# Float16 halves of an image made in the attention loop, and a 7x7 depthwise convolution with 12 matmuls in place of 18 per channel and strip

### Which function is being tuned?

```python
# x: (1, 256, 256, 128) float32
x = x + attention(group_norm(x))        # rows attend along the row: 4 heads of 32, layer norm first
x = x + gated_conv(group_norm(x))
def gated_conv(x):                      # circular 7x7 depthwise filters, per channel
    gate_A = sigmoid(conv(x, gA)); gate_B = sigmoid(conv(x, gB))
    a = A_spatial * gate_A              # A_spatial is zero outside a 7x7 square at the corner
    b = conv(x, kB) * gate_B
    # 8 equal steps of h = sigmoid(-a) * h + sigmoid(a) * (softplus(b) + 1e-6)
    return h @ W_out + b_out
```

### What does the change do?

In the attention loop x1 is made in a scaled form (the residual is multiplied by a power of two `s0`, which the output weights also hold). GpSimd, which already computed x1 minus a mean for the statistics, now also writes its float16 high and low halves, interleaved by 32 channels, and these are stored to the halo layout in place of the float32 x1. The convolution loads the halves as they are; it has no centring, scaling or splitting left. The group norm's scale is multiplied into the taps in the corner stage, and the rest of the mean is added by two extra rows of the side matmul. The side pixels (6 columns of 14 rows, 84 partitions, plus those two rows) are a block of their own, loaded from device memory, and one matmul each for the three products takes all of a block's sides, where three took them before. The taps of a group of 8 channels are loaded by one large DMA with their zeros, and seven smaller ones bring those of the sides and the two rows. Statistics gain a few small operations that find `s0`; setup loses the layout of the taps.

```diff
--- before.py
+++ after.py
@@ -43,12 +43,18 @@
 BH, BW = 8, 16
 assert BH * BW == P
 HB, WB = N // BH, N // BW
-PITCH = BW + 2 * R
+PITCH = 20
 WROWS = BH + 2 * R
-TAPROWS = TAPS * 2 * PITCH
-FLAT = TAPROWS + BW
-XSCALE = 16.0
+FIRST = BW - 1 - R
+FLAT = 2 * WROWS * 2 * PITCH
+FRONT = (BH - 1) * 2 * PITCH
+SIDE_ROWS = 2 * TAPS + BH - 1
+SIDE_COLS = 2 * BW + 2 * 2 * R
+SIDE_FLAT = SIDE_ROWS * SIDE_COLS
+SIDE_PX = 2 * R * WROWS
+SHIFT_ROWS = 2
...
                 s = u % 2
                 for t in range(WT):
                     sp.dma_start(row_of(nat[t], r), x1[s][:, t, :]).then_inc(stored[s], 16)
-                    sp.dma_start(row_of(halo[t], r + BH), x1[s][:, t, :].rearrange("p (q c) -> p q c", c=CCH))\
-                        .then_inc(stored[s], 16)
+
+            def store_halves(r, u):
+                s = u % 2
+                for t in range(WT):
+                    sp.dma_start(row_of(halo[t], r + BH), halves[s][:, t, :, :, :].rearrange("p q a c -> p q (a c)"))\
+                        .then_inc(halves_out[s], 16)
 
             for r in range(2):
                 load(r, r)
@@ -607,15 +635,19 @@
                 if before(i, N - AHEAD - 2):
                     hold(sp, gv_done, i + (AHEAD + 1), sp_passed)
                     load(i + (AHEAD + 2), u + AHEAD + 2)
-                if u >= 1:
+                if u >= 1 and before(i, N + 1):
                     hold(sp, x1_ready, i, sp_passed)
                     store(i - 1, u - 1)
                     if before(i, N - 1):
                         residue(i + 1, u + 1)
-
-            run(sp, step, N + 1)
+                if u >= 3:
+                    hold(sp, low_ready, i - 2, sp_passed)
+                    store_halves(i - 3, u - 3)
+
+            run(sp, step, N + 3)
...
                     dve.wait_ge(stored[s], (r - s) * (8 * STORES))
                     dve.wait_ge(acc_done, r - 1)
-                dve.tensor_tensor(x1[s][:, :, :].rearrange("p t c -> p (t c)"), or_ps[:, 0, :],
-                                  xin[s][:, :, :].rearrange("p t c -> p (t c)"), ALU.add).then_inc(x1_ready, 1)
+                dve.scalar_tensor_tensor(x1[s][:, :, :].rearrange("p t c -> p (t c)"),
+                                         xin[s][:, :, :].rearrange("p t c -> p (t c)"), b["s0"][:, 0:1], or_ps[:, 0, :],
+                                         ALU.mult, ALU.add).then_inc(x1_ready, 1)
 
             for r in range(AHEAD):
...
             def accumulate(r, u):
                 if u >= 1:
                     pool.wait_ge(pool_own, r * 3)
-                pool.tensor_tensor(dev[:, :, :], x1[u % 2][:, :, :], bcast_rows(b["mean0"][:, :], WT), ALU.subtract)\
-                    .then_inc(acc_done, 1)
+                    hold(pool, low_ready, r, pool_passed)
+                pool.tensor_tensor(dev[:, :, :], x1[u % 2][:, :, :], bcast_rows(b["mean0s"][:, :], WT), ALU.subtract)                    .then_inc(acc_done, 1)
                 pool.wait_ge(acc_done, r + 1)
+                parts = dev[:, :, :].rearrange("p t (q c) -> p t q c", c=CCH)
+                if u >= 2:
+                    hold(pool, halves_out[u % 2], (r - u % 2) * (8 * STORES), pool_passed)
+                pool.tensor_copy(halves[u % 2][:, :, :, 0, :], parts).then_inc(high_ready, 1)
+                hold(pool, high_ready, r + 1, pool_passed)
+                pool.tensor_tensor(halves[u % 2][:, :, :, 1, :], parts, halves[u % 2][:, :, :, 0, :], ALU.subtract)\
+                    .then_inc(low_ready, 1)
                 pool.tensor_tensor(sq[:, :, :], dev[:, :, :], dev[:, :, :], ALU.mult).then_inc(pool_own, 1)
                 pool.tensor_tensor(b["acc"][:, 0, :], b["acc"][:, 0, :], flat_dev, ALU.add).then_inc(pool_own, 1)
...
             sq = d["square"]
+            sp.dma_start(d["x1h"][:, 0:BH], d["x1h"][:, N:N + BH]).then_inc(halo_done, 16)
+            sp.dma_start(d["x1h"][:, N + BH:HPAD], d["x1h"][:, BH:2 * BH]).then_inc(halo_done, 16)
             for dst, src, n in ((0, N - R - R, R + R), (R + R, 0, R + R + 1)):
                 for dst2, src2, n2 in ((0, N - R - R, R + R), (R + R, 0, R + R + 1)):
...
 
-            sp.dma_start(d["x1h"][:, 0:BH], d["x1h"][:, N:N + BH]).then_inc(halo_done, 16)
-            sp.dma_start(d["x1h"][:, N + BH:HPAD], d["x1h"][:, BH:2 * BH]).then_inc(halo_done, 16)
+            sp.wait_ge(zeroed, 2)
+            for at0 in (0, FRONT + C * FLAT):
+                sp.dma_start(d["flat"][:, at0:at0 + FRONT], zero[:, :]).then_inc(taps_out, 16)
+            sp.wait_ge(flat_ready, 2)
+            sp.dma_start(d["flat"][0, FRONT:FRONT + C * FLAT].rearrange("(c x) -> c x", x=FLAT),
+                         flat[:, :, :, :, :].rearrange("p a r k u -> p (a r k u)")).then_inc(taps_out, 16)
+            sp.wait_ge(rows_ready, 2)
+            sp.dma_start(d["shift"], offs[:, :, :, :].rearrange("p a r x -> p a (r x)")).then_inc(taps_out, 16)
+            sp.wait_ge(side_ready, 4 * R)
+            sp.dma_start(d["side"], side[:, :, :, :].rearrange("p s r x -> p s (r x)")).then_inc(taps_out, 16)
+            sp.wait_ge(taps_out, 16 * 5)
             sp.wait_ge(halo_done, 32)
+        @block.gpsimd
+        def _(pool):
+            pool.memset(flat[:, :, :, :, :], 0.0).then_inc(zeroed, 1)
+            pool.memset(zero[:, :], 0.0).then_inc(zeroed, 1)
+            pool.memset(offs[:, :, :, :], 0.0).then_inc(zeroed, 1)
+            pool.memset(side[:, :, :, :], 0.0).then_inc(zeroed, 1)
 
         @block.vector
         def _(dve):
...
+            dve.wait_ge(column_done, 1)
+            ch.step(dve.tensor_scalar(column[:, 0:1], cps[:, 0:1], peak[:, 3:4], None, ALU.mult))
+            ch.step(dve.tensor_scalar(taps[:, :, :], b["ktaps"][:, :, :], column[:, 0:1], None, ALU.mult))
+            dve.wait_ge(zeroed, 1)
+            high, low = (flat[:, a, 0:TAPS, :, FIRST:FIRST + TAPS] for a in range(2))
+            tapped = taps[:, :, :].rearrange("p k (t u) -> p t k u", u=TAPS)
+            dve.tensor_copy(high, tapped).then_inc(flat_ready, 1)
+            dve.wait_ge(flat_ready, 1)
+            dve.tensor_tensor(low, tapped, high, ALU.subtract).then_inc(flat_ready, 1)
+
+            ch.step(dve.tensor_reduce(const[:, 1, :], taps[:, :, :], AX.X, ALU.add))
+            ch.step(dve.tensor_scalar(const[:, 0, :], const[:, 1, :], cps[:, 1:2], -1.0 / HALF_TOP, ALU.mult, ALU.mult))
+            ch.step(dve.tensor_copy(const_h[:, 0, :], const[:, 0, :]))
+            ch.step(dve.tensor_tensor(const_h[:, 1, :], const[:, 0, :], const_h[:, 0, :], ALU.subtract))
+            for a in range(SHIFT_ROWS):
+                if a == 0:
+                    dve.wait_ge(zeroed, 3)
+                dve.tensor_copy(offs[:, a, :, :].rearrange("p r (k u) -> p r k u", k=2)[:, :, :, 0:BW], const_h[:, a, :].unsqueeze(1).unsqueeze(3).to_broadcast([C, BH, 2, BW]))\
+                    .then_inc(rows_ready, 1)
+            dve.wait_ge(flat_ready, 2)
+            dve.wait_ge(zeroed, 4)
+            for far in range(2):
+                for m in range(R):
+                    n = R - m if far else m + 1
+                    j = FIRST + (m + R + 1 if far else 0)
+                    col = 0 if far else BW - 1 - m
+                    wide = side[:, far * R + m, TAPS:2 * TAPS, :].rearrange("p t (k u) -> p t k u", k=2)
+                    dve.tensor_copy(wide[:, :, :, col:col + n], flat[:, 0, 0:TAPS, :, j:j + n]).then_inc(side_ready, 1)
+                    col = BW + (R if far else R - 1 - m)
+                    dve.tensor_copy(wide[:, :, :, col:col + n], flat[:, 1, 0:TAPS, :, j:j + n]).then_inc(side_ready, 1)
...
             return ctx.enter_context(nc.sbuf_tensor(name, shape, dt))
 
-        raw = [sb(f"cv_raw{j}", [P, XP, WB, CCH]) for j in range(PIECES)]
-
-        xc = [sb(f"cv_xc{s}", [P, 2, XR, WB, CCH], F16) for s in range(2)]
-        xl = [sb(f"cv_xl{s}", [P, 2, XR, WB, CCH], F16) for s in range(2)]
+        xm = [sb(f"cv_xm{s}", [P, XR, WB, 2, CCH], F16) for s in range(2)]
+        xs = [sb(f"cv_xs{s}", [P, SROWS, WB, 2, CCH], F16) for s in range(2)]
         tk = [sb(f"cv_tk{g}", [P, TG, 2, WROWS, 2, PITCH], F16) for g in range(TGS)]
+        ts = [sb(f"cv_ts{g}", [P, TG, BH, SIDE_COLS], F16) for g in range(TGS)]
...
-            sp.sem_inc(low_ready, PIECES)
-
-            def load(q, s, j):
-
-                hold(sp, low_ready, q * (STRIPS * PIECES) + (s * PIECES + j + 1), sp_passed)
-                v = d["x1h"][ds(q + s // STRIPS, 1), (s % STRIPS * SROWS + j * XP) * BH:(s % STRIPS * SROWS + (j + 1) * XP) * BH].squeeze(0)
-                v = v.rearrange("(a h) m b c -> h m a (b c)", h=BH).rearrange("h m a x -> (h m) a x")
-                sp.dma_start(raw[j][:, :, :, :].rearrange("p a b c -> p a (b c)"), v).then_inc(raw_in[j], 16)
-
-            def sides(q, s):
-                k = s % 2
-                sp.wait_ge(zeroed, 1 if k == 0 else TGS + 2)
-                hold(sp, low_ready, q * (STRIPS * PIECES) + ((s + 2) * PIECES), sp_passed)
-                for r in range(R):
```

(174 more changed lines are left out.)

131 lines of the change are left out of this document (61 added, 70 removed).

### What did one profiled run look like?

One profiled execution on the slowest core, in us unless ns is written; L12 is line 12 of the kernel. 1 busy time (PEld: TensorE's weight loads), 2 busy tenths in 40 slices (PEclk: granted clock), 3 DMA queues, 4 the chain that ended last, 5 costly groups with the idle time before them and its releaser, 6 DMA issues. The chain is left out here.

```text
span 3747.4 us, 98846 instructions
## 1 busy us (share of the span) xinstructions
PE 2958.4 (79%) x28695; PEld 2540.6 (68%) x28695; DVE 2568.4 (69%) x8195; ACT 2211.7 (59%) x5951; POOL 1845.7 (49%) x1899
## 2 busy tenths in 40 slices
PE   0176667999999999999999999307999898935565
PEld 0166666777777777777777777206999898934555
DVE  6899996888888888888888888485555454511222
ACT  0133333888888888888888888303555455522222
POOL 0377774445555555444444445226667565303444
PEclk9999999999999999999999999758999899968899
DMA  7444442333333333333333333328475848366654
GB/s 286 149 148 144 143 138 85 72 78 78 78 78 77 78 78 78 78 78 78 78 78 78 78 78 78 102 55 149 126 186 128 157 132 165 89 228 248 249 190 187
DMA packets 660340, 457.26 MB, mean 122 GB/s; under 512 B 312231, under 2 KB 591034, under 8 KB 652843
## 3 DMA queue, kind: packets, MB, share of 16 engines
q1 hardware_dynamic: 644062, 354.44, 37.2%
q10 hardware_dynamic: 16128, 100.67, 7.0%
HBM read 271.28 MB, written 170.15 MB: 118 GB/s over the span
## 5 line engine op out<-in xcount | busy, mean ns | idle before, releaser
L826 ACT ACTIVATE at_p<-at_p,at_top 128x256 f32<-128x256 f32 x2048 | 1016.3, 500 | 13.6 <-DVE at_top L740 3.1
L1173 PE MATMUL cv_cp<-cv_tk,cv_xc 128*128 128x96 f16 (+1 forms) x4608 | 691.4, 259 | 98.6 <-DMA cv_xl<-cv_xc 70.7
L740 DVE CUSTOM_DVE_ANT_0 at_p<-at_s,nbias 128x256 f32<-128x256 f32 x2048 | 759.7, 418 | 1.6 <-PE at_s L648 1.2
L1173 PE MATMUL cv_cp<-cv_tk,cv_xl 128*128 128x36 f16 (+1 forms) x4608 | 622.5, 220 | 9.7 <-issue 9.7
L1173 PEld LDWEIGHTS cv_cp<-cv_tk,cv_xc 128*128 128x128 f16 x4608 | 549.3, 157 | 105.2 <-issue 104.1
L662 PE MATMUL at_ptp<-ident,at_p 128*128 128x128 f32 x4096 | 587.2, 276 | 2.3 <-ACT at_p L826 2.3
L866 POOL TENSOR_TENSOR at_rb<-at_rec,half 128x256 f32<-128x256 f32 x256 | 158.0, 617 | 861.9 <-DVE at_rec L755 861.9
L1173 PEld LDWEIGHTS cv_cp<-cv_tk,cv_xl 128*128 128x128 f16 x4608 | 564.8, 154 | 9.3 <-issue 6.3
L662 PEld LDWEIGHTS at_ptp<-ident,at_p 128*128 128x128 f32 x4096 | 458.7, 141 | 88.5 <-issue 84.2
L834 ACT ACTIVATE at_pt<-at_ptp 128x512 f32<-128x512 f32 x512 | 305.8, 597 | 187.6 <-PE at_ptp L662 152.4
L1149 POOL TENSOR_TENSOR cv_raw<-cv_raw,mean 128x1024 f32<-128x1024 f32 x80 | 240.6, 3007 | 345.6 <-DMA cv_raw<-x_halo 345.6
(11 more groups left out here) (148 smaller groups left out, 6197.1 us busy)
## 6 DMA issues: line engine op xcount, KB each, us to landing
cv_raw<-x_halo SPq DMA_DIRECT2D x80, 512.0 KB, 7.1
st_x<-in_x_dram SPq DMA_DIRECT2D x8, 4096.0 KB, 12.1
no_x<-in_x_dram SPq DMA_DIRECT2D x512, 64.0 KB
zn_transposed<-no_z ACTq DMA_DIRECT2D x64, 512.0 KB, 3.2
at_znt<-zn_transposed SPq DMA_DIRECT2D x256, 128.0 KB, 2.2
at_x<-in_x_dram SPq DMA_DIRECT2D x512, 64.0 KB
x_rows<-at_x SPq DMA_DIRECT2D x512, 64.0 KB
x_halo<-at_x SPq DMA_DIRECT2D x512, 64.0 KB
```

Source lines behind the costliest of these rows:

```text
L740: last = dve.tensor_tensor_reduce(out=probs[u % 2][:, h, j, :], in0=s_ps[h][:, j, :], in1=b["nbias"][:, j, h, :], scale=1.0, scalar=3.0e38 ...
L826: last = act.activation(row, row, ACT.Exp, scale=-1.0, bias=top[u % 2][:, j, h:h + 1], accum_out=tot[u % 2][:, j, h:h + 1])
L1173: last = nc.tensor.matmul(to, blocks, taps, start=last is None, stop=(high == 1 and arow == 2 and side == 1))
```

### How fast was the old version?

| what | value |
|---|---|
| time, median of 3 runs (lowest to highest) | 3746.58 us (3745.19 to 3757.86) |
| the profiled execution's own time, and its span | 3749.25 us, 3747.4 us |
| mean granted TensorE clock of the span | 0.948 |
| attention, corner, convolution, output: where they start | about 640, 2383, 2498 and 3300 us |
| convolution: first and last start of a matmul | 2550.9 and 3298.4 us |
| busy over the span: PE, DVE, ACT, POOL | 79%, 69%, 59%, 49% |

### What did the forecast say?

TensorE was taken to set the convolution's pace, by number of matmuls more than columns. Convolution 244 us less, attention and small chains 18 us more: 3747 - 244 + 18 = 3521 us; predicted 3525 us, between 3450 and 3610 us.

### Did it help?

Run time went up by 5.8%.

The changed kernel takes 3966.64 us (median of 4 runs, 3957.14 to 3973.32); beside it the kernel before took 3745.89 us (median of 4). The ratio is 1.0582, 95% interval 1.0549 to 1.0615: 221 us slower. The profiled execution has a span of 3971.5 us and a mean granted TensorE clock of 0.917.

The account below looks back on a forecast made before the run.

Parts of the forecast that it names:

- The waits at the three changes of channel chunk: Convolution: some 11 MB of taps per chunk arrive in one strip of about 31 us; 35 us allowed for waits.
- Twelve matmuls: Convolution, one channel and strip: four matmuls of 256 columns and eight of 96 take 960 ns, against 1318 ns for eighteen.
- the weight given to count and columns: Convolution: the number of matmuls counts more than their columns; twelve take 878 ns at equal cost, 1044 ns with wide ones dearer.
- 71 us of waits for side copies: Convolution before the change: waits counted within the 748 us from first to last matmul.
- The start: Convolution before its first matmul: only loads remain, put at 30 us against 52 us before.
- The attention: Attention: GpSimd's two more operations per row fit in its 3.2 us wait; 10 us added for extra waits.
- the small chains: Statistics and corner stages: longer chain of small operations, mostly under the wait for the corner's patches; 8 us added.
- The sum: Whole kernel: 3747 - 244 + 18 = 3521 us.
- The way to the other side that was named: Convolution bound by DMA: 142 MB at 152 GB/s takes 930 us, kernel about 3890 us; slower by over 0.5%: 0.03.
- larger packets: Convolution's DMA: larger packets were said to speak against its traffic running at only 152 GB/s.

### Why was the prediction wrong?

The forecast was 3525 us, 3450 to 3610 us, with 0.95 on faster; measured were 3966.6 us against 3745.9 us. The main cause of the slowdown is that TensorE starves on the convolution's taps. Behind its first matmul it waited 280 us (211.2 us until a tap group's last load, 68.6 us at four places where the next strip's image load stood in the queue behind the taps), against 55 us before. With the taps of the first 32 channels kept for all the kernel took 3734.3 us, and with the same number of bytes and pieces read at other source strides 3701.1 us. That one source pattern, in which the 128 rows of a tap load start 2 bytes apart in 8 runs of 16, is worth 265 us, more than the whole loss of 221 us.

**The waits at the three changes of channel chunk were put at 35 us.** This step failed. It counted 11 MB of taps per chunk and assumed that long pieces come quickly. Its own figures spoke against it: 11 MB beside a strip of 31 us and a wait of 12 us is about 260 GB/s for the taps alone, where the trace had 152 GB/s in all. In the changed kernel a group of 8 channels, 2.29 MB and its sides, takes 25 us, with 133 GB/s in the stretch, while TensorE needs 11 us for its 96 matmuls. A piece of 17,920 bytes is not slow in itself: read with 128 equally spaced rows, even 512 bytes apart or at odd addresses, groups came every 9 to 13 us. The actual pattern, 8 steps of 80 bytes around 16 steps of 2 bytes, began eight pieces at a time, and each took 1.31 us in place of 0.67 us. Waits and the slower clock around them (granted 0.67 in a stretch of stop and go, 1.00 where strips follow without a gap) cost 915 - 16 x 38.0 = 307 us, 272 us more than the 35 us. Of the 307 us, 60 us lie in the first chunk, for whose own taps behind the first matmul the forecast had no term. With equally spaced tap rows first to last matmul fell from 915 to 663.5 us, so 252 us of the 272 us are the pattern's. What of the pattern is slow, its shape or how close its rows lie, stays open.

**Twelve matmuls were put at 960 ns.** They took 1188 ns (38.0 us for 32 channels at full clock), which is 117 us more over the 16 strips. With the weight operand's elements 64 bytes apart, as before, twelve take 955 ns. That bears out the weight given to count and columns, though 960 ns was only the middle between 878 ns (columns cost nothing) and 1044 ns, and its closeness is partly luck. What was missed is that the change lays high and low halves side by side, so that the elements of a weight load stand 128 bytes apart; that alone costs 19 ns per matmul, a quarter of one. With the closer elements as the only edit the kernel took 3912.2 us, 54 us less, since a faster TensorE waited longer for the taps (243.8 us in place of 211.2 us). Almost two thirds of what twelve in place of eighteen could give are lost in it: 1318 ns before, 1188 ns now, 955 ns without the wider step, so 233 of 363 ns. The forecast also counted 71 us of waits for side copies within the 748 us from first to last matmul; 53.2 us of them were the start's own wait, ahead of the first matmul. The sum doesn't use the 71 us.

**The start was put at 30 us.** The first matmul came 59 us after the stage began, 52 us before. Here too the slow tap load is in front: with equally spaced rows the wait was 38.8 us instead of 60.0 us, so about 21 of the 29 us missed are the pattern's, and by the rest the term was too small in itself.

**The attention was given 10 us, and the small chains 8 us.** The attention grew by 27 us and the corner by 21 us; the setup and statistics did not grow. That GpSimd's two added operations fit in its idle time was right, but it now waits for a store two rows back before it may write the halves, 459.7 us in 206 rows, and the broadcast of the reciprocals, which TensorE waits for, queues behind that. Two rows from the waits of the changed kernel, 900 to 2300 us, and below them the weight load of the same product before the change, whose wait had no releaser in the trace:

```profile
POOL at_halves L914 <- DMA x_halo<-at_halves: 459.7, 206, 2.6
...
PEld at_or L716 <- POOL at_rb L899: 99.8, 206, 0.7
```

```profile
PEld at_or L684 <- issue: 85.6, 208, 0.4
```

So the wait for the broadcast is new only in part, some 14 us in these rows. In the corner the added operations of VectorE, about 5 us from the reciprocal to the last copy of the side taps, do lie under the wait for the patches. But the patches had landed 61 us after the stage began, 40 us before: the copies of the halo rows now stand in the queue ahead of them, and these 21 us are the corner's whole growth. These two readings are of the traces only; no run tried them.

**The sum.** 3521 us as forecast, with 272 us for waits and clock, 117 us for the stride, 29 us for the start, 17 us in the attention, 13 us in the corner and 3 us in the output, is 3972 us, the span of the profiled execution. With the two large ones taken away together (equally spaced tap rows, close weight elements) the kernel took 3640.9 us, 31 us above the range still: its 16 strips at their undisturbed pace are 493 us, as against the 491 us of the forecast, but waits and clock cost 607 - 493 = 114 us. So the 35 us were too little for the fast pattern too, once TensorE ran at the pace that was forecast; and even as it was, at 38.0 us a strip, waits and clock were 663.5 - 608 = 55 us.

The way to the other side that was named, a convolution bound by DMA with the kernel at about 3890 us, had a chance of 0.03, far too low. It was dismissed on "larger packets", which is a property of the pieces and not of the pattern that they are read by. It was right in that DMA held the stage up, but not in how: undisturbed strips ran at TensorE's pace, and DMA was not short of capacity at the changes of chunk either; it was held to 133 GB/s in stretches where other strides got 317 to 329 GB/s.

### What carries over to other kernels?

Before a load is made large, look at its outermost dimension on both sides, at whether the pattern folds into one dimension of 128 rows and at how close its rows lie (the runs don't tell which of the last two counted); then take its rate from a short run, not from the size of its pieces. When a layout is changed for the DMA's sake (halves interleaved for one load), ask which operand then reads it at a wider step: here TensorE's weights paid for it in every matmul. A forecast that trades engine work for DMA traffic should price the one stretch where the traffic is needed at once, not the average of the stage.

### What did the runs show of the hardware that was not expected?

- The pace of the convolution's matmuls depends on the distance of the elements of the weight operand (float16, 128x128, and 84x128 for the sides): 99.0 ns per matmul at 128 bytes, 79.6 ns at 64 bytes, at the full clock and with moving operands of the same shapes. The Trainium skill, "TensorE: Matmul & The Clock Gate", section "Weight-path perf modes — Fast Weight Load (FWL) and DoubleRow", gives the fast load's read pattern as packed or strided; both steps here are strided, and the wider one cost 19 ns. The trace doesn't show whether these loads were fast loads.
- A load of 128 pieces of 17,920 bytes took 25 us per group (with its sides) or 9 to 13 us, depending only on the strides between the pieces' starts. A piece took a median of 1.31 us or 0.67 us, and in the slow pattern eight began at a time. Starts 2 bytes off a boundary and rows 512 bytes apart over one another cost nothing that shows (3706.5 and 3706.7 us against 3701.1 us). In the slow pattern the same bytes as eight loads of 2240-byte pieces made the kernel faster by 143 us; such a piece took 0.092 us, 24 GB/s, as against 14 GB/s for a long one. The number of pieces at a time doesn't explain that, and no run here does.
